# Rewriting the head and the first slots of a routed-experts and quantised-FFN kernel

## What was changed

One scale now serves the first three experts, and the second scale is for the fourth alone. The first three slots take their scales from the scale columns directly. The tables of scales by slot are computed on GpSimd, as is the clamp of the FFN weights. The PSUM banks of the transposed groups are dealt anew. A product's matmuls with high row parts start before the low row parts are there. Sums, conversions and clamps of the FFN weights come two slots later. The first four slots are written out one by one on each engine, and rows are normalised three slots ahead instead of four.

```diff
...
-        nmax_ps = bank[1]
+        nmax_ps = [bank[1][:, 0:P], bank[5][:, 0:P]]
...
-        CT_BANK = [2, 3, 4, 5, 6, 7, 2, 3, 6, 7, 2, 3, 6, 7, 6, 7]
+        CT_BANK = [4, 5, 2, 3, 6, 7, 2, 3, 6, 7, 6, 7, 6, 7, 2, 1]
...
-        ABS = steps(*range(12))
-        QUANT = steps(*range(4, 16))
-        MEAN = {3: 0, 7: 1, 11: 2}
+        ABS = steps(*range(2, 14))
+        QUANT = steps(*range(6, 18))
+        MEAN = {5: 0, 9: 1, 13: 2}
...
-            return SCALES[0 if g < KC else 1]
+            return SCALES[0 if g < NX * KC else 1]
...
+                pool.wait_ge(scale_cols, 6)
+                pool.wait_ge(off_ok, NX + 3)
+                for i, (to, k) in enumerate(((z_scale, Z_SC), (h_scale, H_SC), (y_scale, Y_SC))):
+                    if i:
...
+                    nc.gpsimd.tensor_scalar(of_b, is_b[:, :], col(SCALES[1], k), None, ALU.mult).then_inc(of_b_ok, 1)
+                    nc.gpsimd.tensor_scalar(to[:, :], is_a[:, :], col(SCALES[0], k), None, ALU.mult).then_inc(of_a_ok, 1)
...
+                    nc.gpsimd.tensor_tensor(to[:, :], to[:, :], of_b, ALU.add).then_inc(slot_scales_ok, 1)
...
-            for s in range(4):
-                slot_r(s)
-                gather(3 + s)
+            slot_r(0)
+            gather(3)
+            slot_r(1)
+            gather(4)
+            gather(5)
+            slot_r(2)
+            for s in range(6, 12):
+                gather(s)
+            slot_r(3)
+            for s in range(12, 15):
+                gather(s)
+            slot_tables()
+            slot_r(4)
+            slot_r(5)
+            for s in range(15, NS):
+                gather(s)
+            slot_r(6)
...
-            for t in range(NS + 1):
-                if t + 4 < NS:
-                    slot_r(t + 4)
-                for s in range(7 + 3 * t, min(10 + 3 * t, NS)):
-                    gather(s)
+            for t in range(4, NS + 1):
+                if t + 3 < NS:
+                    slot_r(t + 3)
...
                     nc.gpsimd.tensor_scalar(w_chunk(c).bitcast(I32), w_chunk(c), col(wscale, c // WN), 0.0,
                                             ALU.mult, ALU.add).then_inc(w_int, 1)
+                    pool.wait_ge(w_int, c + 1)
+                    if c >= 2:
+                        pool.wait_ge(wT_ok[c % 2], 16 * (c // 2))
+                    nc.gpsimd.tensor_scalar(w_tern[c % 2][:, :], w_chunk(c).bitcast(I32), 1.0, -1.0,
+                                            ALU.min, ALU.max).then_inc(w_q, 1)
...
+                if t < NX:
+                    act.wait_ge(scale_cols, 3)
+                    of_z = col(SCALES[0], Z_SC)
                 else:
                     act.wait_ge(slot_scales_ok, 3)
-                nc.scalar.activation(g_a[:, :], z_ps[t % 2], ACT.Silu, scale=col(z_scale, t)).then_inc(g_ok, 1)
+                    of_z = col(z_scale, t)
+                nc.scalar.activation(g_a[:, :], z_ps[t % 2], ACT.Silu, scale=of_z).then_inc(g_ok, 1)
...
-                if g % KC == 0 and g <= KC:
-                    act.wait_ge(c_scale_ok, 1 + g // KC)
+                if g in (0, NX * KC):
+                    act.wait_ge(c_scale_ok, 1 + g // (NX * KC))
...
-            for g in range(KC):
-                group_hi(g)
-            norms(3)
+            group_hi(0)
+            group_hi(1)
+            group_hi(2)
             slot_xn(0)
+            group_hi(3)
+            slot_xh(0)
             slot_xn(1)
-            slot_xh(0)
             group_hi(4)
             group_hi(5)
+            slot_silu(0)
+            group_hi(6)
             slot_xh(1)
-            group_hi(6)
             group_hi(7)
+            slot_hh(0)
             slot_xn(2)
+            group_hi(8)
+            group_hi(9)
+            slot_silu(1)
+            slot_xh(2)
+            group_hi(10)
+            group_hi(11)
+            norms(3)
+            slot_hh(1)
+            slot_xn(3)
+            slot_silu(2)
+            slot_xh(3)
+            for g in range(NX * KC, E * KC):
+                group_hi(g)
+            slot_hh(2)
+            slot_xn(4)
             def tile_xc(u, par):
@@ -681,33 +743,36 @@
                 for _, cols, _ in halves(u):
                     nc.scalar.activation(qi[:, cols], hw[par][:, cols], ACT.Copy, scale=sh[:, par, 12:13]).then_inc(qi_ok, 1)
-            for t in range(NS):
+            def weight_abs(t):
+                for c in ABS.get(t, []):
+                    act.wait_ge(w_in[c], 32)
+                    if c:
+                        act.wait_ge(w_abs, c)
+                    nc.scalar.activation(w_junk[:, :], w_chunk(c), ACT.Abs, accum_out=col(wsum, c)).then_inc(w_abs, 1)
+            weight_abs(2)
+            slot_silu(3)
+            slot_xh(4)
+            slot_xn(5)
+            weight_abs(3)
+            slot_xh(5)
+            slot_hh(3)
+            slot_xn(6)
+            for t in range(4, NS):
                 slot_silu(t)
                 if t + 2 < NS:
                     slot_xh(t + 2)
-                if t == 0:
-                    slot_xn(3)
-                    group_hi(8)
-                    group_hi(9)
-                if t == 1:
-                    for g in range(10, 14):
-                        group_hi(g)
-                if t == 2:
-                    group_hi(14)
...
-                for c in ABS.get(t, []):
-                    act.wait_ge(w_in[c], 32)
-                    if c:
-                        act.wait_ge(w_abs, c)
...
+                weight_abs(t)
                 slot_hh(t)
-                if t + 4 < NS:
-                    slot_xn(t + 4)
+                if t + 3 < NS:
...
-                if g >= FIRST_ROUND:
+                if CT_BANK[g] == 1:
+                    pe.wait_ge(h_ok, 2)
+                elif g >= FIRST_ROUND:
                     before = max(i for i in range(g) if CT_BANK[i] == CT_BANK[g])
                     pe.wait_ge(ct_lo, before + 1)
...
-                nc.tensor.matmul(nmax_ps[:, g * P:(g + 1) * P], ones_f, diag, start=True, stop=True).then_inc(nmax_ok, 1)
+                if g:
+                    pe.wait_ge(hl_ok, 2)
+                nc.tensor.matmul(nmax_ps[g], ones_f, diag, start=True, stop=True).then_inc(nmax_ok, 1)
+            transpose_group(FIRST_ROUND - 1)
+            keep_warm(6)
             spread_norms(0)
-            for g in range(FIRST_ROUND - 1, 8):
-                transpose_group(g)
-            keep_warm(10)
-            spread_norms(1)
-            keep_warm(8)
-            pe.wait_ge(off_ok, NX + 1)
+            keep_warm(12)
...
-            def product(ps, rows, off):
-                n = 0
-                for part, cpart in ((0, 0), (0, 1), (1, 0)):
-                    for k in range(KC):
-                        n += 1
-                        last = nc.tensor.matmul(ps, rows[:, part * KC + k, :],
-                                                CT[:, bass.ds(off + (cpart * KC + k) * D, D)],
-                                                start=(n == 1), stop=(n == 3 * KC))
+            def product(ps, rows, off, part, cpart):
+                for k in range(KC):
+                    last = nc.tensor.matmul(ps, rows[:, part * KC + k, :],
+                                            CT[:, bass.ds(off + (cpart * KC + k) * D, D)],
+                                            start=(part == 0 and cpart == 0 and k == 0), stop=(part == 1 and k == KC - 1))
                 return last
             def slot_z(s):
                 off = pe.value_load(off_i[0:1, s:s + 1], min_val=0, max_val=(E - 1) * CE)
+                pe.wait_ge(xh_ok, s + 1)
+                if s <= NX:
+                    pe.wait_ge(ct_hi, KC * (s + 1))
+                if s >= 2:
+                    pe.wait_ge(h_ok, s - 1)
+                if s == NX:
+                    pe.wait_ge(ct_lo, E * KC)
+                product(z_ps[s % 2], xT[s % 2], off, 0, 0)
+                if s < NX:
+                    pe.wait_ge(ct_lo, KC * (s + 1))
+                product(z_ps[s % 2], xT[s % 2], off, 0, 1)
                 pe.wait_ge(xl_ok, s + 1)
-                if s <= NX:
-                    pe.wait_ge(ct_lo, KC * (s + 1))
-                if s >= 2:
-                    pe.wait_ge(h_ok, s - 1)
-                product(z_ps[s % 2], xT[s % 2], off).then_inc(z_ok, 1)
+                product(z_ps[s % 2], xT[s % 2], off, 1, 0).then_inc(z_ok, 1)
             def slot_y(s):
                 off = pe.value_load(off_i[0:1, s:s + 1], min_val=0, max_val=(E - 1) * CE)
-                pe.wait_ge(hl_ok, s + 1)
+                pe.wait_ge(hh_ok, s + 1)
                 if s >= 2:
                     pe.wait_ge(added, s - 1)
                 else:
-                    pe.wait_ge(ct_lo, max(g for g in range(E * KC) if bank[CT_BANK[g]] is y_ps[s]) + 1)
-                product(y_ps[s % 2], hT[s % 2], off).then_inc(y_ok, 1)
+                    pe.wait_ge(ct_lo, 2 * KC - 1 + s)
+                product(y_ps[s % 2], hT[s % 2], off, 0, 0)
```

(221 more changed lines are left out.)

5 lines of the change are left out of this document (1 added, 4 removed).

## The computation

```python
def reference(x, itok, ctx, w_gate, w_up, w_down, ln_weight):
    xn = _layernorm(x)                       # over the 512 features
    expert = minimum(itok // (25000 // 4), 3)
    for e in range(4):
        g = silu(xn @ ctx[e].T)
        u = xn @ ctx[e].T
        y = (g * u) @ ctx[e].T
        out = where(expert == e, y, out)
    x = x + out
    xn = _layernorm(x)
    # bit_linear: rows quantised to 8 bits, weights to -1, 0, 1 by their mean |w|
    h = silu(bit_linear(xn, w_gate)) * bit_linear(xn, w_up)      # 2048 features
    h = rms_norm(h, ln_weight)
    return x + bit_linear(h, w_down)
```

## The kernel as it stood

| what | value |
|---|---|
| time, median of 3 runs | 345.69 us (344.44 to 347.81) |
| the profiled execution, its own time | 344.62 us |
| its span | 342.9 us |
| TensorE matmul busy | 308.5 us (90%) |
| VectorE busy | 270.8 us (79%) |
| ScalarE busy | 215.5 us (63%) |
| GpSimd busy | 207.1 us (60%) |
| DMA, mean | 129 GB/s |

### Its profile

How to read it: one execution, slowest core, us unless ns; L and a number is a source line. 1 busy time by engine, 2 the same in 40 slices (tenths; PEclk the granted TensorE clock), 3 DMA queues, 4 the chain that set the end, 5 groups by cost and what they waited for, 6 DMA issues and landing times. The chain is left out here.

```text
span 342.9 us, 5603 instructions
## 1 busy us (share of the span) xinstructions
PE 308.5 (90%) x1499; PEld 152.8 (45%) x1500; DVE 270.8 (79%) x579; ACT 215.5 (63%) x303; POOL 207.1 (60%) x276
## 2 busy tenths in 40 slices
PE   2595789999999999989979999999999999999873
PEld 2543445555544545544434444344444444444331
DVE  5849666679999999866778888898888898887730
ACT  3745668768557544333777776877768877677620
POOL 2342454653344355211777799799978999799841
PEclk9969899999999999999999999999999999999998
DMA  6898159808996466630042244642343442344360
GB/s 223 309 328 304 32 150 385 324 3 199 206 237 157 87 114 170 124 76 3 14 77 41 53 107 95 76 103 71 91 93 76 107 104 71 90 102 94 67 153 31
DMA packets 77709, 44.14 MB, mean 129 GB/s; under 512 B 68144, under 2 KB 68144, under 8 KB 77552
## 3 DMA queue, kind: packets, MB, share of 16 engines
q1 hardware_dynamic: 74880, 34.62, 41.7%
q0 software_dynamic: 2800, 9.18, 7.8%
HBM read 22.81 MB, written 4.19 MB: 79 GB/s over the span
## 5 line engine op out<-in xcount | busy, mean ns | idle before, releaser
L888 PE MATMUL psum<-WT,STAGE 128*128 128x512 bf16 x512 | 120.0, 379 | 1.9 <-DVE STAGE L1254 1.9
L496 POOL TENSOR_TENSOR STAGE<-STAGE 128x512 f32<-128x512 f32 x64 | 81.3, 1271 | 27.2 <-DVE STAGE L1254 26.8
L888 PEld LDWEIGHTS psum<-WT,STAGE 128*128 128x128 bf16 x512 | 49.9, 98 | 62.6 <-DVE STAGE L1254 2.9
L903 PE MATMUL psum<-WT,CT 128*128 128x512 bf16 x256 | 64.6, 379 | 5.2 <-DMA CT<-STAGE 5.2
L1254 DVE SCALAR_TENSOR_TENSOR STAGE<-psum,sx,STAGE 128x512 f32<-128x512 f32 x64 | 47.9, 748 | 14.9 <-ACT STAGE L662 9.2
L825 PE MATMUL psum<-CT,xT 128*128 x228 | 53.7, 386 | 2.6 <-issue 2.3
L825 PE MATMUL psum<-CT,hT 128*128 x228 | 52.3, 379 | 1.9 <-DVE CT L1077 1.6
L662 ACT ACTIVATE STAGE<-psum,sx 128x512 f32<-128x512 f32 x64 | 43.2, 675 | 14.5 <-PE psum L888 14.5
L682 ACT ACTIVATE STAGE<-STAGE,sh 128x2048 int16<-128x2048 f32 (+1 forms) x17 | 32.2, 1901 | 29.9 <-DVE sh L1282 29.9
L460 POOL TENSOR_TENSOR rx<-ve,half_neg 128x1 f32<-128x1 f32 x19 | 10.6, 556 | 59.2 <-DVE ve L1092 59.2
L903 PEld LDWEIGHTS psum<-WT,CT 128*128 128x128 bf16 x256 | 24.7, 98 | 36.4 <-DMA CT<-STAGE 7.2
(11 more groups left out here) (154 smaller groups left out, 405.0 us busy)
## 6 DMA issues: line engine op xcount, KB each, us to landing
STAGE<-experts_dram SPq DMA_DIRECT2D x4, 1024.0 KB, 9.5
STAGE<-w_gate_dram SPq DMA_DIRECT2D x8, 512.0 KB, 9.7
STAGE<-w_up_dram SPq DMA_DIRECT2D x8, 512.0 KB, 9.3
STAGE<-w_down_dram SPq DMA_DIRECT2D x8, 512.0 KB, 4.7
STAGE<-ln_weight_dram SPq DMA_DIRECT2D x1, 1024.0 KB, 6.4
CT<-STAGE SPq DMA_TRANSPOSE x17, 4.2
X<-x_dram,idx POOLq DMA_INDIRECT x16, 5.5
STAGE<-STAGE SPq DMA_TRANSPOSE x16, 2.4
```

Source lines behind the costliest of these rows:

```text
L496: nc.gpsimd.tensor_tensor(hw[par][:, c * D:(c + 1) * D], h[:, c * D:(c + 1) * D], lnw[:, c * D:(c + 1) * D], ALU.mult).then_inc(hw_ok, 1)
L888: last = nc.tensor.matmul(ps[pair(n)].rearrange("p (c i) -> p c i", i=P), qxT[par][:, k, :], block_w[:, k, :, :], start=(k == 0), stop=(k ...
L903: last = nc.tensor.matmul(d_ps[par].rearrange("p (c i) -> p c i", i=P), qT[par][:, k, :], rows_w[:, k, :, :], start=(k == 0), stop=(k == F ...
```

## Timing with the edit

The kernel now needs 2.8% less time.

The changed kernel took 335.41 us (median of 4 runs, 335.02 to 337.71), the kernel before 345.36 us (median of 4 runs taken with it). The ratio is 0.9724, with a 95% interval of 0.9671 to 0.9776: 2.8% faster. The profiled executions span 342.9 us before and 333.6 us after, 9.3 us less.

The account below looks back on a forecast made before the run. From about 47 us on, TensorE was taken to set the order at some 6.2 us a slot. Gains of 7 and 1 us minus a 2 us loss made 6 us less: 339.5 us, range 333.5 to 346.5 us.

Parts of the forecast that it names:

- the head: Kernel start to third z product: product expected near 40 us instead of 48.95, gaining about 7 us with transposes still owed.
- the transition: From slots to FFN: later last clamp, with the first FFN tile's transpose queued behind it on SyncE, loses about 2 us.
- the clamps: In the slots: moving the clamps (29.7 us) from VectorE to GpSimd saves TensorE perhaps 1 us of small gaps.
- The strongest way to the other side: In eleven slots: GpSimd needs over 7 us each and paces them, making about 352 us; slower by over 1%: chance 0.12.

## Afterwards

### Why the prediction was right, and which term it mis-sized

The forecast was 339.5 us, from a gain of 7 us in the head, 1 us in the slots and a loss of 2 us at the transition to the FFN. The kernel took 335.4 us. The direction was right, and the range held the time. The main cause of the outcome is two gains, 7.1 us in the head and 3.8 us in the slots, against a loss of 2.8 us at the transition. The largest single cause that a run shows is the move of the clamps to GpSimd: it alone took the kernel before from 344.81 to 338.95 us.

**The head, forecast 7 us, measured 7.1 us** at the fifth z product (54.34 against 61.45 us). The reasons given were that the second scale leaves the first slots, that the first Silu needs no table, and that four groups of transposes move back. The pieces were not as forecast, and that they still add up to 7 us is luck. The first z product started at 23.0 us and not near 22, and the third at 36.9 us, not near 40. Then 3 us were given back in the fourth and fifth slots, which the forecast did not have: a lead of 12.1 us, of which 1.9 us of transposes were still owed, shrank to 7.1 us. The timeline of the changed kernel there:

```profile
46.36 0.68 DVE L1183 BATCH_NORM_STATS2 st<-X 128x6 f32<-128x512 f32 x1
...
47.53 0.57 POOL L465 TENSOR_TENSOR rx<-ve,half_neg 128x1 f32<-128x1 f32 x1 [2.28 <-DVE ve L1191]
...
48.49 0.81 ACT L652 ACTIVATE xn<-X,nmr,rx 128x512 f32<-128x512 f32 x1 [2.77 <-POOL nmr L468]
...
49.36 0.66 PE L876 MATMUL psum<-ident,xn 128*128 128x128 f32 x4 [1.43 <-ACT xn L652]
```

The fifth slot's row statistics stand on VectorE behind four `group_lo`, `slot_xl` and `slot_hl`, start at 46.36 us, and GpSimd, ScalarE and TensorE wait one after the other. GpSimd's slot tables end at 45.2 us and are not what holds it. With two scales put back into the head, the fifth z product came 2.5 us later, of which the clock may hold a part (0.66 from 20 to 30 us against 0.83); with every product waiting for its low parts first, 1.5 us later. What is left of the head's 7 us was not taken apart by a run. A part of it can be clock as well: from 30 to 40 us the granted clock was 0.83 in the kernel before and 1.00 in the changed one. The same head program, in the execution with the clamps back on VectorE, had 1.00 from 20 to 30 us too and reached the fifth z product at 52.68 us, 8.8 us ahead of the kernel before.

**The clamps, forecast 1 us, measured 3.8 us in the slots of the changed kernel.** This is the term that was mis-sized, and the hold-up behind it is not in the forecast. With the clamps alone moved to GpSimd the kernel before took 5.9 us less, 4.9 of them in the slots; with them alone moved back, the changed kernel took 347.8 us instead of 335.4, with 5.9 us more in the slots and 7.4 us more at the transition.

The forecast read what the clamps cost from TensorE's gaps, 0.6 us in the 20 us from 100 us on, and called them small. But this window also held 102 of TensorE's matmuls and transposes, where the changed kernel's holds 110. The forecast put a slot at 6.2 us; from z product to z product they took 6.44 us on average and up to 7.5 us, where the changed kernel's take 6.05 us, with a few up to 6.7. Busy time hid this: the page of the profile says that matmuls are pipelined and their ends modelled.

That VectorE was 19.69 of 20 us busy stood in the same row, and 2.47 us for a clamp in another, and the forecast counted both as work. A large part of it was waiting: each of ten clamps lay across a conversion on GpSimd and took up to 2.83 us, where one that meets none takes 1.22 us. With one wait added to the kernel before, so that GpSimd converts only when VectorE has clamped, all twelve clamps took 1.22 us and the kernel 340.85 us instead of 344.7. Of the 4.9 us that the moved clamps gain in the slots, keeping the two apart thus gains 4.0; the rest lies in the last of these slots (7.07 against 5.64 us), where a clamp of 1.22 us on VectorE still stands ahead of the product of Silu and z.

The Trainium skill's page "SBUF — State Buffer", section "Who interferes with whom", says that a copy, cast or tensor_scalar of VectorE in a two-port mode contends with GpSimd for a shared SBUF port pair: whichever issues first has it for the whole instruction, and the other is blocked. The traces agree: the clamp at 108.68 us ends 1.08 us behind the conversion that started 0.23 us before it. Placing both on GpSimd puts them in one program, where they cannot meet.

**The transition, forecast a loss of 2 us, measured 2.8 us in the trace and 2.95 us by a run.** The mechanism was the one forecast: the last clamp comes later, and the first FFN tile's DMA transpose stands behind the last weight chunk's on SyncE. With the two transposes exchanged the kernel took 332.46 us, and TensorE's wait was gone.

**The strongest way to the other side** had GpSimd pace the slots with a clamp of 4 us. The clamp took 1.89 us there, GpSimd was busy 15.28 of 20 us, and most slots took TensorE 6.05 us. Its sum was too high as well: a conversion of 2.05 us, a clamp of 4 us and row scalars of 0.55 and 0.26 us in the trace before make 6.9 us a slot and not over 7, so 0.7 us over the 6.2 us assumed for TensorE, and over eleven slots about 347 us and not 352.

**What no step had:** the FFN took 1.2 us less. The program did not change there. The kernel before has a wait of 1.49 us for a DMA transpose of hidden rows at 223.57 us that the changed kernel has not; why it is gone was not tested. The clock does not explain it, as the last 16 matmuls took 3.63 us in both executions.

### What to carry to other kernels

When VectorE and GpSimd both stream large SBUF tiles, compare each instruction's shortest duration with its median: a pair at 1.22 and 2.8 us was the sign here that it is held up, and either a wait that keeps the two apart or one engine for both removed it. In a TensorE-bound stretch count the instructions in a window, or the distance between equal instructions, instead of its busy time. When work is scheduled later, look at what stands behind its last piece in every queue, a DMA queue above all: here issuing one transpose ahead of another was worth 2.95 us.

### What the runs showed of the hardware that was not expected

The hold-up of VectorE by GpSimd is nearly complete: across a conversion of 1.98 us a clamp of 1.22 us gets 0.14 us of its work done. GpSimd's own clamp of 128x2048 int32 to bf16 takes 1.89 us, which is less than the 2.4 to 2.8 us that VectorE's takes when it is held up.

The granted clock falls or not after the same idle time. In the changed kernel TensorE stood idle for 2.62 us before its first FFN products, and they ran at 1.00; in the run with two scales in the head it stood idle for 2.61 us at the same place, and the same 8 matmuls took 3.46 instead of 1.89 us, at a granted clock of 0.73 over the 5.9 us from their start, a part of which was thus at the lower of the two levels (1.2 GHz). The end of the kernel shows the same: the last 16 matmuls took 3.63 us after an idle time of 2.64 us in one execution, and 5.31 us after 2.58 us in another. A difference of 2 us between two single profiles of this kernel can be that alone.
